# Flamingo block with gated experts: the last batch's sums moved by products, routing's waits and tables rearranged, weight loads held back

### Which function is being tuned?

```python
def _L0_xattn_ref(x, c, Wq, bq, Wk, bk, Wv, bv, Wo, bo):      # x, c: (8, 256, 512)
    q = einsum('oc,bct->bot', Wq, x) + bq; k = ... Wk, c ...; v = ... Wv, c ...
    q, k, v = (each reshaped to B, 16 heads, 16, 512)
    p = softmax(einsum('bhkt,bhks->bhts', q, k) * SCALE, axis=-1)
    out = einsum('bhts,bhks->bhkt', p, v).reshape(B, 256, T)
    return einsum('oc,bct->bot', Wo, out) + bo
def _L0_ffn_ref(hidden_states, gate_w, w1, w2, w3):
    x = hidden_states.reshape(-1, 512)
    top_w, top_i = top_k(softmax(x @ gate_w.T), 2)            # 12 experts
    cw = weights of the two chosen experts, made to sum to 1
    for e in range(12):
        out = out + (silu(x @ w1[e].T) * (x @ w3[e].T)) @ w2[e].T * cw[:, e:e + 1]
x = x + tanh(g_xattn[0]) * _L0_xattn_ref(_layernorm(x), ctx_2048, ...)
x = x + tanh(g_ffn[0]) * _L0_ffn_ref(_layernorm(x), ...)
```

### What does the change do?

- For the last batch the sums of half of the rows are gathered, spread and paired with the values by fp32 products with a selection matrix `pick`, built by GpSimd from the identity in the space of `cs`. One pair of products per half gives the sums spread over the rows, another moves the values of the second half. VectorE inverts all 512 columns of each from PSUM. The first half is done in slot 8, the second in slot 9. The sums still go out by DMA for the check of their bounds.
- In slot 9 normalisation statistics, variances, transposes and logits go by halves; the logits of batch 6 are made in slot 9 before them.
- The 48 quarters of weights are placed anew: slots 1 to 9 had 8, 4, 4, 4, 4, 4, 4, 10, 4 and the tiles 2; now 7, 4, 4, 4, 4, 5, 6, 9, 1 and the tiles 4. The first four loads wait until the first stacks are read.
- VectorE and TensorE no longer wait for the tokens' store ahead of the routing (GpSimd does, ahead of the gathers). Each expert's load waits for that expert's own stores.
- The two tables `til_w` are made by VectorE instead of GpSimd.

```diff
+        STEPS = {0: (), 1: (4, 6, 8, 10, 12, 13, 14), 2: (2, 7, 12, 14),
+                 3: (2, 7, 12, 14), 4: (2, 7, 12, 14), 5: (2, 7, 12, 14),
+                 6: (2, 7, 9, 12, 14), 7: (2, 5, 7, 9, 12, 14), 8: (0, 2, 4, 6, 9, 10, 12, 13, 14),
+                 9: (2,)}
...
# SyncE
+                    if c and not b_:
+                        wait(sp, g.os, bc, GROUPS, GROUPS)
+                        last_sums(1)
+                    elif c:
...
+                        if b_ and not a:
+                            sp.wait_ge(g.zl, 16 * (B + 1))
+                            sp.wait_ge(g.shared, 1)
+                            for j in range(GH):
+                                over_sums(j, osum[1 - par], 1)
+                            weights(10, 13)
                         wait(sp, g.x2l, bc, 1, 1, s_bog)
...
-            for n in range(2):
-                sp.wait_ge(s_wst[n], 16 * (2 * NE - 1))
             for e in range(EB // 2, NE):
...
+                for n in range(2):
+                    sp.wait_ge(s_wst[n], 16 * 2 * (e + 1))
# GpSimd
+                        pool.memset(cs[:, 0], 0.0).then_inc(g.sel, 1)
+                        pool.wait_ge(g.sel, 1)
+                        eye = ident[:, :].rearrange("p (k h c) -> p k h c", h=2, c=DK)
+                        for n, into, of in ((NUM0, 0, 0), (NUM1, 1, 0), (DEN0, 0, 1), (DEN1, 1, 1)):
+                            pool.tensor_copy(pick[:, n, :, into, :], eye[:, :, of, :]).then_inc(g.sel, 1)
...
-            pool.wait_ge(s_hot, 1)
-            for n, values in enumerate((w_hi, w_lo)):
-                pool.tensor_tensor(til_w[:, :, n, :], til_tok[:, :, 0, :],
-                                   values[:, :].unsqueeze(2).to_broadcast([P, TOP * NT, TILES]), ALU.mult)\
-                    .then_inc(s_tilw, 1)
# ScalarE
-                                for n in range(2):
-                                    load_quarter(At(None, 0, n))
...
-                        for n in range(2, WFS):
+                        act.wait_ge(g.qk, KQ_READS)
+                        for n in range(WFS):
                             load_quarter(At(None, 0, n))
...
-            for n in range(2):
-                act.wait_ge(s_wst[n], 16 * (2 * NE - 1))
             for e in range(EB // 2):
+                for n in range(2):
+                    act.wait_ge(s_wst[n], 16 * 2 * (e + 1))
# VectorE
+                        if last_b and v == DEN_AT:
+                            dve.wait_ge(g.shared, 1)
+                            dve.reciprocal(zc[:, 0, :], MA[:, :]).then_inc(g.rz, 1)
+                            best(g.best, 0, NT - 2 * CT)
...
+                def last_normed():
+                    of = osum[(B - 1) % 2]
+                    dve.wait_ge(g.oz, OZ * (B - 1) + OZ_LAST + 16)
+                    dve.wait_ge(g.rz, B)
+                    dve.tensor_tensor(on[:, 0, :], of[:, 0, :], zc[:, 0, :], ALU.mult).then_inc(g.rz, 1)
...
+                    dve.wait_ge(g.shared, 2)
+                    dve.reciprocal(zc[:, 1, :], S[0][:, 0:T]).then_inc(g.rz, 1)
...
+                    dve.wait_ge(g.shared, 3)
+                    dve.wait_ge(g.rz, B + 4)
+                    dve.tensor_tensor(on[:, 1, :], S[0][:, T:2 * T], zc[:, 1, :], ALU.mult).then_inc(g.on, 1)
...
-                dve.wait_ge(g.xnst, 16 * B + 16)
                 dve.wait_ge(g.c_free, NCU * B + 1)
...
-            dve.sem_inc(s_done, 1)
-            dve.wait_ge(s_done, 2)
-            best(s_best, NT - CT, NT)
+            best(s_best, NT - 2 * CT, NT)
...
+            def weighted(n, values):
+                dve.tensor_tensor(til_w[:, :, n, :], til_tok[:, :, 0, :],
+                                  values[:, :].unsqueeze(2).to_broadcast([P, PAIRS, TILES]), ALU.mult).then_inc(s_tilw, 1)
+
+            weighted(0, w_hi)
             dve.wait_ge(s_tab, 1)
...
+            weighted(1, w_lo)
             dve.wait_ge(s_tab, 2)
# TensorE
+                def shared(into, of0, of1, m):
+                    pe.wait_ge(g.sel, 5)
+                    for n, of in enumerate((of0, of1)):
+                        pe.wait_ge(g.os, GROUPS * (B - 1) + 2 * m + 1 + n)
+                        last = pe.matmul(into, picked(of), osum[(B - 1) % 2][:, CT * n + m, :], start=(n == 0), stop=(n == 1))
+                    last.then_inc(g.shared, 1)
...
+                    if not (a or b_):
+                        pe.wait_ge(g.exp, 2 * VS * B)
+                        shared(S[0][:, 0:T], DEN0, DEN1, 1)
+                        shared(S[0][:, T:2 * T], NUM0, NUM1, 1)
+                        output(At(None, 0, B - 2), "lg", a)
```

More of the change, by code:

```diff
@@ L83, in __init__ @@
         self.ok = sem("ok")
+        self.sel, self.shared = sem("sel"), sem("shared")
         if guard:
@@ L189, in flamingo_kernel @@
         osum = [sb(f"osum{i}", [P, GROUPS, T], F32, att) for i in range(2)]
+        cs = sb("cs", [P, 2, CT, T], F16, att)
+        xs = sb("xs", [P, 2, CT, T], F16, att)
+        xn = sb("xn", [P, CT, T], F32, att)
+        kf = sb("kf", [P, CT, T], F32, att)
         ocz = sb("ocz", [P, 2, CT, T], F32, att)
@@ L325, in flamingo_kernel, with picked @@
         ON_AT, LN_AT, XN_AT, CS_AT, XN2_AT, SPLIT_AT = 5, 6, 8, 10, 11, 3
+        DEN_AT, BIAS_AT = 11, 13
+        NUM0, NUM1, DEN0, DEN1 = range(4)
+        OZ_LAST = 16 * GH
+        def picked(n):
+            return pick[:, n].rearrange("p k h c -> p (k h c)")
         def bank(name):
@@ L338, in head @@
             return (j // 2) * (H // CT) + 2 * group + j % 2
+        STEPS = {0: (), 1: (4, 6, 8, 10, 12, 13, 14), 2: (2, 7, 12, 14),
+                 3: (2, 7, 12, 14), 4: (2, 7, 12, 14), 5: (2, 7, 12, 14),
+                 6: (2, 7, 9, 12, 14), 7: (2, 5, 7, 9, 12, 14), 8: (0, 2, 4, 6, 9, 10, 12, 13, 14),
+                 9: (2,)}
         def quarters(t):
[L342 to L350, removed]
-            else:
-                steps = (2, 7, 12, 14)
+            if t.i is None and t.add not in (2, 3, 4, 5):
+                steps = STEPS[t.add]
+                first = At(None, 0, sum(len(STEPS[n]) for n in range(t.add)))
+            else:
+                steps = STEPS[t.add]
+                first = At(t.i, len(steps) * t.mul, sum(len(STEPS[n]) for n in range(t.add)))
             return [(v, first.before(-n)) for n, v in enumerate(steps)]
@@ L395, in tiles @@
         def tiles(eng, step):
-            first = TR - 1
+            first = 2 * TR - 1
             rounds = (TILES - first - 1) // TR
@@ L492, in slot @@
                         load_next()
-                    if c:
-                        bc = t.before(2)
+                    bc = t.before(2)
+                    if c and not b_:
+                        wait(sp, g.os, bc, GROUPS, GROUPS)
+                        last_sums(1)
+                    elif c:
                         wait(sp, g.os, bc, GROUPS, GROUPS, s_bog)
@@ L534, in slot @@
                         weights(5, 10)
-                    else:
+                    elif b_:
                         weights(0, 9)
+                        sp.wait_ge(g.os, GROUPS * (B - 1) + 2)
+                        sp.wait_ge(g.on, B)
+                        last_sums(0)
+                        weights(9, 10)
                     if c:
@@ L635, in slot @@
                         lo_part(nxt, xs, xn, g.xh, g.xl)
-                    if c:
-                        inverse_spread(bc, mv2, veps2, rstd2, g.mv2, g.veps2, g.rstd2)
+                    if c and b_ and not a:
+                        pool.wait_ge(g.a_full, NA * B)
+                        pool.memset(cs[:, 0], 0.0).then_inc(g.sel, 1)
[3 more added lines that the diff above has]
+                            pool.tensor_copy(pick[:, n, :, into, :], eye[:, :, of, :]).then_inc(g.sel, 1)
+                    if c:
+                        if b_:
+                            inverse_spread(bc, mv2, veps2, rstd2, g.mv2, g.veps2, g.rstd2)
+                        else:
+                            for m in range(CT):
+                                pool.wait_ge(g.mv2, CT * (B - 1) + m + 1)
+                                pool.tensor_scalar(veps2[:, m:m + 1], mv2[:, m, 1:2], EPS, None, ALU.add)\
+                                    .then_inc(g.veps2, 1)
+                                pool.wait_ge(g.veps2, B + m)
+                                pool.tensor_tensor(rstd2[:, m:m + 1], veps2[:, m:m + 1], neg_half[:, m:m + 1], ALU.pow)\
+                                    .then_inc(g.rstd2, 1)
                         wait(pool, g.x2h, bc, 1, 1)
@@ L776, in attention @@
                 act.wait_ge(g.pv, B * VS)
-                act.wait_ge(g.oz, OZ * B + 16)
+                act.wait_ge(g.oz, OZ * (B - 1) + OZ_LAST + 16)
             both_runs(act, attention)
-            for n in range(2):
-                act.wait_ge(s_wst[n], 16 * (2 * NE - 1))
             for e in range(EB // 2):
+                for n in range(2):
+                    act.wait_ge(s_wst[n], 16 * 2 * (e + 1))
                 if e >= 1:
```

(102 more changed lines are left out.)

66 lines of the change are left out of this document (31 added, 35 removed).

### Where does the old version spend its time?

The page is one execution under the profiler, slowest core; times in us unless marked ns, Lnnn a source line. Parts: engine busy times, 40 slices in busy tenths (PEclk is TensorE's granted clock), DMA queues, the critical chain, the costliest instruction groups (busy, mean ns, idle before and its releaser), DMA issues.

```text
span 772.9 us, 14065 instructions
## 1 busy us (share of the span) xinstructions
PE 636.8 (82%) x4313; PEld 298.2 (39%) x4314; DVE 414.1 (54%) x765; ACT 328.7 (43%) x395; POOL 227.0 (29%) x176
## 2 busy tenths in 40 slices
PE   8397599998989999899774130399999999999992
PEld 6321022322323233233112020366666666666661
DVE  5464658577695867766394555753333343334330
ACT  2076468576766857677761000022222222222220
POOL 3321124123242231421010020523334445444331
PEclk9789689899998999999986555599999999999997
DMA  7739668587776868868677636737777777755433
GB/s 248 243 105 348 187 196 282 160 286 244 227 231 195 291 193 265 271 188 277 203 221 221 201 117 237 260 107 190 199 200 190 190 196 210 197 105 92 82 42 42
DMA packets 64436, 153.44 MB, mean 199 GB/s; under 512 B 8261, under 2 KB 13894, under 8 KB 62854
## 3 DMA queue, kind: packets, MB, share of 16 engines
q1 hardware_dynamic: 44848, 98.58, 37.9%
q0 software_dynamic: 9632, 22.55, 15.4%
q10 hardware_dynamic: 9910, 31.75, 13.3%
HBM read 92.04 MB, written 58.46 MB: 195 GB/s over the span
## 4 chain that ended last, share of the span: by engine, by line
PE 43%; DMA 25%; DVE 13%; issue 8%; SPq 5%; POOL 4%; ACT 1%; POOLq 0%; DVEq 0%; ACTq 0%
PE S L1463 16%; PE O L1484 9%; DMA weight_parts<-wp 8%; DMA residual<-x 5%; PE O L1318 4%; DMA out<-yo,slot_out 4%; DMA q_parts<-qs 3%; PE S L1279 3%; PE MA L1358 2%; DVE wp L877 2%; PE S L1450 2%; PE MA L1379 2%; DMA zl<-osum 2%; PE MC L1358 2%; DVE wp L879 2%
## 5 line engine op out<-in xcount | busy, mean ns | idle before, releaser
L769 ACT ACTIVATE prob<-S 128x1024 f32<-128x1024 f32 x256 | 254.2, 1025 | 144.7 <-PE S L1279 113.1
L1463 PE MATMUL S<-W,xT 128*128 x1032 | 148.7, 301 | 1.2 <-DVE xT L1219 1.2
L1318 PE MATMUL O<-prob,V 128*32 128x512 f32 x1024 | 147.4, 650 | 0.0
L1279 PE MATMUL S<-Q,K 48*128 48x512 f16 x512 | 101.5, 411 | 35.4 <-ACT prob L769 25.3
L1463 PEld LDWEIGHTS S<-W,xT 128*128 128x128 f16 x1032 | 99.6, 98 | 38.4 <-issue 1.4
L687 POOL DMA_INDIRECT out<-yo,slot_out x43 | 68.6, 1594 | 119.5 <-ACT yo L819 78.8
L1279 PEld LDWEIGHTS S<-Q,K 48*128 48x128 f16 x512 | 24.0, 94 | 182.3 <-ACT prob L769 110.8
L1484 PE MATMUL O<-W,hT 128*128 (+1 forms) x344 | 90.3, 381 | 0.9 <-DVE hT L1239 0.9
L1227 DVE SCALAR_TENSOR_TENSOR hh<-S,act 128x320 f32<-128x320 f32 x43 | 21.1, 492 | 122.0 <-PE S L1463 122.0
L879 DVE SCALAR_TENSOR_TENSOR wp<-wf,wp 128x1024 f16<-128x1024 f32 x48 | 69.7, 1452 | 1.7
L877 DVE TENSOR_SCALAR wp<-wf 128x1024 f16<-128x1024 f32 x48 | 41.4, 862 | 37.4 <-DMA weight_parts<-wp 37.4
(11 more groups left out here) (171 smaller groups left out, 675.5 us busy)
## 6 DMA issues: line engine op xcount, KB each, us to landing
wf<-wall ACTq DMA_DIRECT2D x48, 512.0 KB, 6.5
weight_parts<-wp SPq DMA_DIRECT2D x46, 512.0 KB, 7.3
W<-weight_parts SPq DMA_DIRECT2D x10, 2048.0 KB, 10.1
K<-k_parts SPq DMA_DIRECT2D x8, 1024.0 KB, 11.7
Q<-q_parts SPq DMA_DIRECT2D x8, 1024.0 KB, 7.7
k_parts<-ks SPq DMA_DIRECT2D x24, 256.0 KB
q_parts<-qs SPq DMA_DIRECT2D x24, 256.0 KB
ctx<-ctx_in SPq DMA_DIRECT2D x8, 512.0 KB, 8.2
```

Of the source, the lines that this page charges most:

```text
L769: act.activation(prob[:, u % RING, :], S[u % 2][:, :], ACT.Exp, scale=SCALE).then_inc(g.exp, 1)
L1279: last = pe.matmul(S[u % 2][:, s * T:(s + 1) * T], K[par][r0:r0 + rows_, 2 * g4 + n, st * P:(st + 1) * P], Q[par][r0:r0 + rows_, 2 * g4 + ...
L1318: last = pe.matmul(O[g4 % 2][2 * DK * j:2 * DK * (j + 1), :], V[par][:, st, head(g4, j), :], prob[:, u % RING, (j % 2) * T:(j % 2 + 1) * T ...
L1463: last = pe.matmul(ps, xT[par][:, xp * TT + k, :], W[:, bass.ds(off + (w * WCOL + (2 * k + n) * F), F)], start=(k == 0 and (xp, w) == (0, 0)),
```

### How long did it take before?

| what | us |
|---|---|
| time, median of 3 | 775.88 |
| the profiled execution's own time | 774.61 |
| its span | 772.9 |
| TensorE busy / VectorE busy / ScalarE busy / GpSimd busy | 636.8 / 414.1 / 328.7 / 227.0 |
| TensorE busy from 40 to 360 us (320 us) | 291.44 |
| TensorE busy from 420 to 440, 440 to 460, 460 to 480, 480 to 500 us | 4.10, 10.15, 1.65, 6.35 |
| granted TensorE clock in these four | 0.50, 0.59, 0.50, 0.50 |
| TensorE busy from 600 to 760 us (160 us) | 158.97 |
| last sums copied to end of the inverse read back | 424.3 to 439.8 |
| last logits copied | 459.4 |
| first tile's transposes | 498.85 |

### Did it help?

The edit saved 3.1% of the run time.

The changed kernel takes 751.85 us (median of four runs, 750.62 to 756.07) against 775.81 us beside it: 0.9687 of the time before, with a 95% interval of 0.9637 to 0.9737. The profiled execution took 752.08 us, its span is 750.3 us, 22.6 us shorter than the span before.

The account below looks back on a forecast made before the run. It took a chain of waits, no engine, as the bound where attention drains into the expert stage; terms summed to minus 37 us, 6 us taken back for new waits, giving 745 us, from 734 to 758 us.

Parts of the forecast that it names:

- The last sums: Last batch's sums into the expert stage: fp32 products replace the 15.5 us DMA round trip, leaving about 6 us: minus 10 us.
- Normalisation and logits by halves with fewer weight splits among them: Last batch: pipelining normalisation, transposes and logits by halves and dropping most weight splitting there: minus 4 us.
- The 5.59 us ahead of the last maxima: Routing: first maximum waits 5.59 us for semaphores unrelated to logits; this goes, part of minus 11 us with the exponential.
- The exponential behind the expert load: Routing: exponential runs only after ScalarE's wait for the first expert load; issued earlier, that goes, part of minus 11 us.
- The tables: Routing: second table took 3.93 us beside GpSimd, the first 1.6 us; with the products on DVE: minus 3 us.
- The start: Start of the kernel: four weight loads no longer compete with the first stacks: minus 3 us.
- the last slot: Last attention slot: fewer quarters and a new store order give back perhaps 6 us, net of added inverse and maxima.
- 6 us taken back for new waits: 6 us taken back: three quarters more in the two slots before the last, and expert loads closer together.
- added quarters as a risk: Three quarters more in the two slots before the last, named among reasons for the 6 us of new waits.

### Why the prediction's sum came near and where its steps missed

The main cause of the measured 24 us is that two DMA waits left the path between the last attention values and the first tile: the inverse of the softmax sums read back by DMA, and the expert load ahead of the exponential. Of the 22.6 us between the two profiled executions 21.1 us lie on that path, 9.0 us at the sums and 5.6 us at the exponential. With the last batch's sums put back on DMA alone the kernel took 766.6 us, 14.7 us more than the changed one; with the first expert load late again alone it took 764.1 us, 12.3 us more. The changed kernel was not run beside these two; by the ratios to the kernel before beside each, the losses are 12.9 and 9.8 us. Both show on the path: 10.8 us more between the last sums' copy and the first output product in the one, 9.4 us of VectorE waiting for the exponential in the other. The two need not add up, since each also moves what stands beside it.

Step by step, the forecast against the two profiled executions:

- **The last sums, minus 10 us forecast: minus 9.0 us measured.** The products cost what was estimated (2.2 us from the copy to the inverse), the inverse of 512 columns took 3.36 us against an estimate of 3.3 us. That estimate does not follow from the 64-column inverse alone, which scaled by its columns gives 4.4 us; it needs a fixed part as well, as the 16-column inverse of 0.25 us in the same trace shows. What was left ended not with the inverse but with a DMA that the change keeps, the sums gathered for their bounds (6.04 us): the inverse was done 1.2 us before it.
- **Normalisation and logits by halves with fewer weight splits among them, minus 4 us: minus 4.2 us.** The size was right; no run parts the halves from the splits.
- **The 5.59 us ahead of the last maxima, put down to semaphores that have nothing to do with logits: this step failed.** Only 0.5 us went, though the change took out the semaphore from TensorE that had been VectorE's last wait there. The wait is the branch at the end of the attention: every engine loads a word that says whether all sums lay within their bounds, and skips a second, guarded run of the attention if they did. With the branch taken out of the changed kernel the maximum followed the logits at once. In the changed kernel ScalarE passes the same branch between its last weight load (433.11 us) and its first expert load (437.02 us), 3.9 us; without the branch that gap is 0.2 us. The word had been computed at 430.9 us, 12.8 us before VectorE's logits were done, so VectorE was not waiting for it.
- **The exponential behind the expert load, the other part of minus 11 us: right.** VectorE had stood 6.16 us there; from the first maximum to the first table it took 15.3 us before and 9.7 us after. The rows of the kernel before on this and on the tables:

```profile
473.39 0.17 DVE L1105 TENSOR_SCALAR el<-el 128x16 f32<-128x16 f32 x1 [6.16 <-ACT el L792]
...
482.22 2.50 POOL L652 TENSOR_TENSOR til_w<-til_tok,w_hi 128x1376 f16<-128x1376 f16 x1 [25.91 <-DVEq L1170]
...
484.68 3.85 POOL L652 TENSOR_TENSOR til_w<-til_tok,w_lo 128x1376 f16<-128x1376 f16 x1
```

- **The tables, minus 3 us: minus 4.2 us.** GpSimd and VectorE did not share the time, one stood still. GpSimd started its first product at 482.22 us for 2.50 us; VectorE's second table, started at 482.24 us, took 3.93 us, the 2.50 us and 1.4 us more. GpSimd's second product went on until 488.5 us, and the first of VectorE's four one-hot tables took 3.52 us, the others 1.21 us. After the change all take 1.59 and 1.22 us. The Trainium skill, SBUF — State Buffer, "Who interferes with whom", says that a VectorE instruction with two inputs in SBUF contends with a GpSimd instruction that reads SBUF, and that the one issued first holds the other off; by that rule the trace agrees, with these numbers. One of the two products that moved to VectorE now stands ahead of the list of tokens and takes back 0.6 us: the list is copied 0.6 us after its last product ends, where it had followed at once.
- **The start, minus 3 us, and the last slot, minus 6 us, with 6 us taken back for new waits: mis-sized in each term.** With the first weight loads held back the first scores came 4.5 us earlier, and the lead was 8.0 us at 340 us; no run undoes the held loads alone, and slot 1 also has one quarter less. Slot 7 then lost 7.5 us of it, because its added quarters waited for a store that is given out only behind the read of the query stack. The last slot won 2.2 us instead of 6 us (from the third copy of slot 7 to the last copy of slot 8: 65.8 us before, 63.6 us after): weight stores held VectorE 8.0 us less and a 9.0 us wait of TensorE for VectorE's copies went, but the 3.35 us inverse and the maxima stood ahead of the transposes and held TensorE 4.2 us; the rest of the balance was not worked out. The forecast had named added quarters as a risk, but that its net of minus 3 us came near the measured minus 2.7 us is luck: the terms were off on both sides.
- **Without a term of its own in the forecast:** the first gather landed 6.85 us after its issue instead of 4.43 us, and the tiles were 1.3 us longer. Together they took 3.7 us. An expert load was being moved beside the gather before and after; it had been given out 4.5 us ahead of the gather before, and only 2.5 us ahead of it after. In both, and in three other executions in which the chain that ended last runs through that gather, the gather landed 0.2 to 0.7 us behind the load, so by these traces a gather that is given out sooner behind the load waits longer. No run moved the load, so this cause is not shown.

The forecast of 745 us was 6.9 us below the time. Between the profiled executions 8.4 us of the forecast 31 us are missing: 4.9 us of them in the routing, where the wait at the branch was to go and stayed, and 3.7 us in the gather and the tiles; the other terms nearly cancel. That the 5 us at the branch would have reached the end was not shown: without the branch the kernel took 751.6 us. With slot 7 given back its four quarters and the rest spread over nine tiles the kernel took 743.2 us, 9.7 us below the changed kernel beside it (7.5 us between the profiled executions): that is what the two added quarters in slot 7 had cost.

### What carries over to other kernels?

Where a span is bounded by a chain of waits, look at what each engine's program has ahead of the instruction on the chain: here an exponential stood behind a load in ScalarE's order and held VectorE for 6.2 us before the change and 9.4 us when the late load was put back. Work that is spread over slots here shares a queue and two buffers, so before a quarter is added ask which store frees its buffer and what that store is queued behind; two quarters in the wrong slot cost 7.5 us there, spread over tiles nothing. An idle time that the profile calls issue, behind a branch, need not be a semaphore: here it outlived the semaphore that was taken out and went with the branch. And before a difference of some us in the attention is put down to an edit, look whether it is there ahead of the edit: three kernels on one chip differed by 4.5 us at the same copy in slot 3, where their programs were still the same.

### What did the runs show that had not been expected?

In this kernel the long guarded part that is jumped over costs an engine 4 to 5 us: VectorE 5.09 us and ScalarE 3.9 us in the changed kernel, at most 0.2 us in either without it. The DMA view of the changed kernel from 443.6 to 449 us lists one packet on each of the two instruction queues (queue, kind: packets, MB, share):

```profile
q8 instruction: 1, 0.02, 1.1%
q14 instruction: 1, 0.01, 0.4%
```

The Trainium skill, Runtime: NRT & Kernel Launch, "Instruction fetch mechanics", says that a taken branch whose target is not among the pages already loaded makes the sequencer fetch it by DMA before it goes on; by that rule the two packets and the 4.09 us of issue fit, but no run here parted the fetch from the rest of the branch. Without the branch neither queue carried a packet from 420 to 455 us; with it such packets also pass at times at which no engine stands, so their number alone proves nothing.

With the last sums put back on DMA the same place cost 7.06 us and, between the first and the second maximum, another 2.55 us of issue, with one packet on each instruction queue in either wait; so the cost of that branch is not fixed.
